# Turning the activated values into the free half of each up projection's bank, and copying each half by itself

## What was changed

The transposes of `h1` no longer go to bank BH. Half 0 goes to columns 256 to 511 of bank BS, half 1 to the same columns of bank BS + 1; these columns were unused, as the up projection fills columns 0 to 255 of each. `h1_turned` is counted once per half. ScalarE copies each half by itself, as two instructions of 256 columns where there was one of 512, and counts `o_high` after each. TensorE's wait for the whole `o_hi` before the down projection becomes two waits inside its first pass: one before the first matmul, for the first half, and one before the third matmul, for the second. VectorE makes `o_lo` in one instruction that reads both banks, after the second copy.

```diff
-            def three_passes(out, a_hi, a_lo, b_hi, b_lo, low=None, between=None):
+            def three_passes(out, a_hi, a_lo, b_hi, b_lo, low=None, between=None, halves=None):
 ...
                     for k in range(KC):
+                        if halves and i == 0 and k % (KC // 2) == 0:
+                            pe.wait_ge(halves[0], halves[1] + k // (KC // 2) + 1)
                         m = pe.matmul(out, lhs[:, k, :], rhs[:, k, :], start=(i == 0 and k == 0), stop=(i == 2 and k == KC - 1))
@@ turn_h
-                    m = pe.transpose(ps[:, BH, q * P:(q + 1) * P], h1[:, q * P:(q + 1) * P], eye[:, :])
-                if half:
-                    m.then_inc(h1_turned, 1)
+                    m = pe.transpose(ps[:, BS + half, HALF_D + q % 2 * P:HALF_D + (q % 2 + 1) * P], h1[:, q * P:(q + 1) * P], eye[:, :])
+                m.then_inc(h1_turned, 1)
@@ b_tile of TensorE
-                pe.wait_ge(o_high, NT + 2 * k + p + 1)
                 at_least(pe, r2_made, 2 * k + p)
                 three_passes(ps[:, BY, :], o_hi, o_lo, expert_part(w_hi, e), expert_part(w_lo, e),
-                             (h1_copied, 2 * k + p + 1)).then_inc(y1_made, 1)
+                             (h1_copied, 2 * k + p + 1), halves=(o_high, NT + 2 * (2 * k + p))).then_inc(y1_made, 1)
@@ b_tile of ScalarE
-                act.wait_ge(h1_turned, 2 * k + p + 1)
                 at_least(act, y1_made, 2 * k + p)
-                act.activation(whole(o_hi).rearrange("p k t -> p (k t)"), ps[:, BH, :], ACT.Copy).then_inc(o_high, 1)
+                for half in range(2):
+                    act.wait_ge(h1_turned, 2 * (2 * k + p) + half + 1)
+                    act.activation(o_hi[:, HALVES[half]].rearrange("p k t -> p (k t)"), ps[:, BS + half, HALF_D:D], ACT.Copy).then_inc(o_high, 1)
@@ hidden of VectorE
-                at_least(dve, h1_turned, 2 * k + p)
+                at_least(dve, h1_turned, 2 * (2 * k + p))
@@ low_h of VectorE
-                dve.wait_ge(o_high, NT + 2 * k + p + 1)
-                dve.tensor_tensor(whole(o_lo).rearrange("p k t -> p (k t)"), ps[:, BH, :],
-                                  whole(o_hi).bitcast(F32).rearrange("p k t -> p (k t)"), ALU.subtract).then_inc(h1_copied, 1)
+                dve.wait_ge(o_high, NT + 2 * (2 * k + p) + 2)
+                dve.tensor_tensor(o_lo[:, :, :].rearrange("p (h q) t -> p h (q t)", h=2), ps[:, BS:BS + 2, HALF_D:D],
+                                  o_hi[:, :, :].bitcast(F32).rearrange("p (h q) t -> p h (q t)", h=2), ALU.subtract).then_inc(h1_copied, 1)
```

## The computation

```python
x = _layernorm(x + attention(x, ...))
# second block: g, u and y of the token's expert
g = silu(einsum('bsd,fd->bsf', x, W[e]))
u = einsum('bsd,fd->bsf', x, W[e])
y = einsum('bsf,df->bsd', g * u, W[e])
x = _layernorm(x + y)
x = _layernorm(x + mixture_of_48_experts(x, ...))   # top 8 of 48, routed by x
```

## The kernel as it stood

| | |
|---|---|
| median of 3 runs | 907.29 us (906.01 to 908.98) |
| span of the profiled execution | 915.5 us |
| TensorE (PE) busy | 857.3 us, 94% |
| VectorE (DVE) busy | 650.0 us, 71% |
| GpSimd (POOL) busy | 465.5 us, 51% |
| ScalarE (ACT) busy | 402.2 us, 44% |
| `o_hi` copies, first and last start | 347.4 and 502.9 us |

### One profiled run, no edit

One profiled execution on the slowest core, in us unless ns is written; L12 is line 12 of the kernel. 1 busy time (PEld: TensorE's weight loads), 2 busy tenths in 40 slices (PEclk: granted clock), 3 DMA queues, 4 the chain that ended last, 5 costly groups with the idle time before them and its releaser, 6 DMA issues.

```text
span 915.5 us, 18727 instructions
## 1 busy us (share of the span) xinstructions
PE 857.3 (94%) x6020; PEld 722.9 (79%) x6021; DVE 650.0 (71%) x1475; ACT 402.2 (44%) x825; POOL 465.5 (51%) x441
## 2 busy tenths in 40 slices
PE   6899999999999978999999888999999999999985
PEld 4677777777777767888888677998998899888863
DVE  6856776567765774777777887767777677676876
ACT  4332333333333332332332145666666666666634
POOL 0332233433234241465555456776777777777454
PEclk9999999999999998999999899999999999999998
DMA  9461111211112017222322349999999999999975
GB/s 340 145 253 47 48 47 46 92 46 46 46 55 72 25 47 240 88 98 87 108 88 87 115 134 293 293 293 287 291 297 296 293 290 290 292 289 228 247 206 197
DMA packets 72430, 155.24 MB, mean 170 GB/s; under 512 B 9904, under 2 KB 10560, under 8 KB 72000
## 3 DMA queue, kind: packets, MB, share of 16 engines
q1 hardware_dynamic: 50240, 99.81, 33.7%
q0 software_dynamic: 22144, 54.85, 23.5%
HBM read 110.55 MB, written 44.07 MB: 169 GB/s over the span
## 4 chain that ended last, share of the span: by engine, by line
PE 68%; DVE 15%; issue 7%; ACT 4%; DMA 3%; POOL 1%; DVEq 0%; SPq 0%; ACTq 0%; POOLq 0%
PE ps L629 24%; PE ps L1029 18%; PE ps L1049 10%; PE ps L1018 3%; PE ps L734 2%; DVE arena L1514 2%; PE ps L724 2%; DVE arena L1453 1%; DMA xg<-x_rows,place_token 1%; DMA arena<-in_xT 1%; DVE arena L1447 1%; PE ps L810 1%; PE ps L895 1%; ACT o_hi L1267 1%; ACT arena L1119 1%
## 5 line engine op out<-in xcount | busy, mean ns | idle before, releaser
L2170 POOL DMA_INDIRECT y_rows<-arena,place_token x92 | 154.6, 1681 | 66.5 <-issue 48.3
L2159 POOL DMA_INDIRECT xg<-x_rows,place_token x96 | 94.4, 984 | 41.8 <-issue 27.1
L1029 PE MATMUL ps<-arena,raw 128*128 128x192 f32 x576 | 98.2, 327 | 1.4 <-DVE arena L1877 1.3
L1029 PEld LDWEIGHTS ps<-arena,raw 128*128 128x128 f32 x576 | 94.5, 190 | 4.8 <-issue 2.5
L629 PE MATMUL ps<-w_hi,x_hi 128*128 128x512 f32 (+1 forms) x324 | 76.1, 357 | 9.1 <-ACT arena L1119 4.7
L2025 POOL TENSOR_TENSOR arena<-arena,attn_pack 128x512 f32<-128x512 f32 x12 | 15.6, 1304 | 119.1 <-DVE arena L1465 119.1
L1029 PE MATMUL ps<-arena,mid_flat 128*128 128x192 f32 x432 | 73.2, 326 | 0.0
L629 PE MATMUL ps<-w_hi,x_lo 128*128 128x512 f32 (+1 forms) x324 | 73.2, 348 | 0.0
L1029 PEld LDWEIGHTS ps<-arena,mid_flat 128*128 128x128 f32 x432 | 71.0, 190 | 2.2 <-DVE arena L1877 0.3
L629 PE MATMUL ps<-w_lo,x_hi 128*128 128x512 f32 (+1 forms) x324 | 71.7, 343 | 0.0
L629 PEld LDWEIGHTS ps<-w_hi,x_hi 128*128 128x128 f32 x324 | 51.3, 189 | 21.1 <-issue 8.3
(11 more groups left out here) (281 smaller groups left out, 2067.1 us busy)
## 6 DMA issues: line engine op xcount, KB each, us to landing
raw<-in_gu SPq DMA_DIRECT2D x24, 768.0 KB
mid_flat<-in_gu SPq DMA_DIRECT2D x18, 768.0 KB
raw<-in_dn SPq DMA_DIRECT2D x24, 256.0 KB
y_rows<-zero SPq DMA_DIRECT2D x20, 256.0 KB
mid_flat<-in_dn SPq DMA_DIRECT2D x18, 256.0 KB
arena<-in_gu SPq DMA_DIRECT2D x6, 768.0 KB
arena<-in_xT SPq DMA_DIRECT2D x16, 256.0 KB
x_res<-in_x SPq DMA_DIRECT2D x16, 256.0 KB, 2.8
```

Of the source, the lines that this page charges most:

```text
L1029: m = pe.matmul(out, wgu[slot][:, q, part * P:(part + 1) * P], xgT[:, p, q, :], start=(q == 0), stop=(q == KC - 1))
L2159: pool.indirect_dma_start(out=xg[:, place, h, :], out_offset=None, in_=x2_d, in_offset=bass.IndirectOffsetOnAxis(ap=place_token[:, 2 * n + ...
L2170: pool.indirect_dma_start(out=y2_d if p and n < DUAL else y_d, out_offset=bass.IndirectOffsetOnAxis(ap=place_token[:, 2 * n + h:2 * n + h ...
```

## Forecast, written ahead of the run

TensorE was taken to bound the second stage; waits of 6.2 to 8.4 us, less 1 to 2 us, left about 5.5 us: 907.3 - 5.5 = 901.8 us, 8 times in 10 between 896.5 and 905.8.

## Timing with the edit

The kernel now needs 1.4% less time.

| | before | after |
|---|---|---|
| median | 908.13 us (906.01 to 909.87, 4 runs) | 895.88 us (893.67 to 898.42, 4 runs) |
| ratio | | 0.9861, 95% interval 0.9838 to 0.9884 |
| span of the profiled execution | 915.5 us | 894.1 us |
| TensorE / VectorE / GpSimd / ScalarE busy | 857.3 / 650.0 / 465.5 / 402.2 us | 846.0 / 646.2 / 464.7 / 405.7 us |

The kernel became 12.25 us faster (10.5 to 14.7 us by the interval). The two profiled spans differ by more, 21.4 us, because that execution of before was a long one: its second stage began 5 to 6 us later than in the other kernels profiled here, and some of its tiles show single delays that no other trace repeats.

What follows compares the result with a forecast made beforehand.

Steps and rivals of the forecast that it cites:

- That TensorE bounds the stage, and that the wait for the copy is on the path: Heart of the second stage: TensorE busy 61.59 of 66.00 us; much of the rest waits for the high part's copy.
- That neither half would be waited for: Before the down projection: first half copied before TensorE is free, second usable at 443.61, first two matmuls running to 444.09.
- The size of the wait, 6.2 to 8.4 us: Ahead of the down projection: 6.2 us of recorded waits in 14 tiles, up to 19 x 0.44 = 8.4 us.
- The 1 to 2 us taken off for one more wait in TensorE's queue and for VectorE: Each tile: an added TensorE wait, and VectorE's residual addition moving only 0.2 us earlier; 1 to 2 us deducted by judgement.
- That nothing behind the stage absorbs the gain: After the second stage: the third's routing waits for the last tile, so about 5.5 us should reach the kernel's time.
- The way to the other side, half copies and their waits that slow each tile: Second stage: half copies, shared banks and added wait net 0.3 us slower per tile, 5.7 us lost, 913 us; slower 0.06.

## Looking back

### Why the forecast had the side right and the size wrong

The main cause: TensorE no longer stands still for the copy of the activated values ahead of each down projection. From the start of turning the previous tile's output to the start of the down projection it took 0.94 us in a regular tile and takes 0.36 us, 0.58 us less, in a stage that TensorE bounds. Sixteen tiles give 9.5 us, the first two 2.3 us and the last 0.35 us, together 12.1 us beside the 12.25 us measured (908.13 to 895.88 us). The tiles of "before" are read here from a kernel with only the new place of the values. In that one execution the granted clock, 0.50 in the stage's first down projection, returned to full 6.2 us after the projection's start, against 4.2 us in the change. Some 0.8 of the 2.3 us come from that and not from the wait, so the waits give about 11.3 us. With the new place of the values alone the kernel took 909.11 us, and with only the order of ScalarE's waits changed 907.83 us, both the same as before (908.42 us beside them). With the halves copied by themselves but both waited for ahead of the projection it took 904.70 us: the shorter last copy brings about 3.7 us (0.21 us in a regular tile), the start of the projection ahead of it the rest (0.37 us in a regular tile).

- **That TensorE bounds the stage, and that the wait for the copy is on the path: right.** Its busy time in the same 66 us of the stage went from 61.59 us (63.51 us with the new place alone, whose execution has fewer single delays) to 66.00 us, and what each tile no longer waits came off the kernel's time.
- **That neither half would be waited for: right.** The first half's copy ends while TensorE still turns other rows. The second ends 0.58 us after TensorE begins to turn the previous output. The third matmul, the first that needs it, comes at 0.36 + 1.00 / 2 = 0.86 us, if the pass's four matmuls, which take 1.00 us, are evenly spaced. The margin is thinner than forecast: the prediction had TensorE free only at the modelled end of its transposes, 0.60 us after their start, and so the second half ready 0.48 us early (443.61 against 444.09 us); with 0.14 us from a copy's end to TensorE's start it was 0.86 - 0.58 - 0.14 = 0.14 us.
- **The size of the wait, 6.2 to 8.4 us: this term failed.** It was taken from the idle time recorded ahead of matmuls, 0.34 us in a typical tile and 0.44 us in the mean. Idle time is counted from the modelled end of the matmuls ahead. But where nothing waits the projection starts 0.36 us after the start of a group of four transposes whose row says 0.60 us. So a wait costs the recorded idle time plus the part of the group that the next work would have overlapped: 0.34 + (0.60 - 0.36) = 0.58 us. Times 19 that is 11.0 us, and the first tile, which has no previous output to turn, took 1.40 us from turning its second half to the projection and now takes 0.28 us. The kernel that waits for both halves ahead of the projection shows the error at its largest: a cost of 0.36 us in each regular tile with no wait recorded ahead of the matmuls. The rows before the change already told it: two transposes recorded at 0.38 us were followed by the next group after 442.89 - 442.67 = 0.22 us. And the weight loads of the down projection (PEld), which TensorE makes ahead of its matmuls (PE), bear nearly the whole price: 0.57 us in the typical tile, 11.4 us in 18 tiles, where the matmuls' rows have 6.2 us in 14 (both with the single long delays of that execution). These are the kernel before's, the first from its timeline, the others from its view of waits from 345 to 505 us:

```profile
443.82 0.76 PEld L629 LDWEIGHTS ps<-w_hi,o_hi 128*128 128x128 f32 x4 [0.57 <-issue]
...
PEld ps L629 <- issue: 11.4, 18, 1.2
...
PE ps L629 <- ACT o_hi L1267: 6.2, 14, 0.9
```

- **The 1 to 2 us taken off for one more wait in TensorE's queue and for VectorE: nothing of it came.** The up projection starts 2.84 us after the down projection with the new place alone and with the whole change. VectorE's sum with the residual starts 0.57 us after the up projection in one tile of the change (439.90 against 439.33), and 0.20 us after it with the new place alone, so VectorE did fall behind. By the kernel's waits TensorE needs that sum only for the next tile's down projection, which begins at 444.27 us, when the sum has long ended (439.90 + 0.69 = 440.59 us).
- **That nothing behind the stage absorbs the gain: right.** From the start of the last down projection to the end it took 410.9 us with the new place alone and 411.0 us with the change.
- **The way to the other side, half copies and their waits that slow each tile: didn't happen.** ScalarE is busy 405.7 us instead of 402.2 us, 19 x 0.17 = 3.2 us of it for the split copies, and no recorded wait of TensorE for it is left.

With the wait priced by starts, 19 x 0.58 = 11.0 us, and nothing taken off, the forecast would have been 907.3 - 11.0 = 896.3 us; it was 901.8 us, and its lower bound of 896.5 us lay 0.6 us above the time.

### What to carry to other kernels

Price a wait of TensorE by starts: take the time from the start of the group ahead to the start of the one that waited, and set it against the spacing of the same groups where nothing waits. Idle time recorded ahead of matmuls is too low by the tail that would have overlapped, and a wait shorter than that tail isn't recorded there at all. Read the rows of the weight loads beside it: here their idle time came near the price by starts (0.57 against 0.58 us in the kernel before, mostly 0.33 to 0.36 against 0.36 us where both halves were waited for), though under the name "issue". Where one engine's result is only passed on by another, split the hand-over so that the first part is copied while the producer still works and the last part is covered by the consumer's first instructions; here that second effect was worth more than the shorter copy, 0.37 against 0.21 us in a regular tile.

### What the runs showed that was not expected

- A wait that costs TensorE 0.36 us in each regular tile can be missing from the waits of its matmuls altogether, and then stands only in those of its weight loads, put down to "issue" (5.1 us in 16 tiles). So it was in the kernel that waits for both halves ahead of the projection, 904.70 against 895.88 us.
- The granted clock, 0.50 in the stage's first down projection, came back to full 4.2 us after that projection's start in the change, after 4.2 to 4.5 us in three other traces and after 6.2 us in that of the new place alone, where it cost some 0.8 us. Why it was late there stays open.
- A copy or subtraction that reads 256 columns in each of two PSUM banks takes as long as one of 512 columns in one bank: 597 ns for the copy and 692 ns for the subtraction, in the kernel before and with the new place alone.
- Half a copy costs 383 ns where the whole costs 597 ns, so two halves cost 0.17 us more of ScalarE. The Trainium skill's page "ScalarE: Activation LUTs", section "What ACT_TABLE_LOAD costs", gives 0.833 ns for each column beside a fixed part. The trace agrees: (597 - 383) / 256 = 0.84 ns.
- After the change TensorE is without a recorded pause in the heart of the stage, 66.00 of 66.00 us at full granted clock, and the view of waits has no line there for its matmuls or for its weight loads, so no recorded wait is left for another change of order to take away; waits too short to be recorded may still be.
